# Weight tiles loaded in pairs: one 2 MB transfer into two neighbouring ring slots

**Profile.** One profiled execution on the slowest core, in us unless ns is written; L12 is line 12 of the kernel. 1 busy time (PEld: TensorE's weight loads), 2 busy tenths in 40 slices (PEclk: granted clock), 3 DMA queues, 4 the chain that ended last, 5 costly groups with the idle time before them and its releaser, 6 DMA issues.

```text
span 263.4 us, 2523 instructions
## 1 busy us (share of the span) xinstructions
PE 206.4 (78%) x768; PEld 58.1 (22%) x768; DVE 129.0 (49%) x194; ACT 16.1 (6%) x20; POOL 0.2 (0%) x4
## 2 busy tenths in 40 slices
PE   0575666675842879999999997999778878877993
PEld 0000000000000033343333432222222222222441
DVE  0265645454550531012120123999757777667884
ACT  0000000000000004132142221000000000000000
POOL 0000000000000000000000000000000000000000
PEclk9997775766575559999999999999999999999999
DMA  6999999999999999999999843999999999996786
GB/s 257 427 424 419 425 422 422 419 424 423 422 408 427 410 415 412 415 415 410 413 414 417 358 163 124 379 403 394 419 429 424 430 424 427 425 429 272 308 355 253
DMA packets 16757, 101.81 MB, mean 386 GB/s; under 512 B 1648, under 2 KB 1648, under 8 KB 6896
## 3 DMA queue, kind: packets, MB, share of 16 engines
q1 hardware_dynamic: 13440, 83.89, 77.8%
q10 hardware_dynamic: 3312, 17.85, 16.5%
HBM read 84.95 MB, written 16.78 MB: 386 GB/s over the span
## 4 chain that ended last, share of the span: by engine, by line
DMA 48%; PE 47%; issue 2%; DVE 1%; SPq 1%; DVEq 0%
DMA ring<-wdd 27%; PE main_ps L152 22%; DMA ring<-wdu 21%; PE gen_ps L132 14%; PE main_ps L171 11%; DVE turned L185 1%; SPq L97 0%; DVE x_sb L225 0%; DVE neck L191 0%; SPq L102 0%; SPq L121 0%; DVEq L225 0%; DVEq L191 0%
## 5 line engine op out<-in xcount | busy, mean ns | idle before, releaser
L132 PE MATMUL gen_ps<-ring,small_sb 128*32 128x512 f32 x512 | 89.5, 779 | 51.2 <-DMA ring<-wdd 35.6
L185 DVE STREAM_TRANSPOSE turned<-gen_ps 128x512 f32<-128x512 f32 x64 | 45.9, 717 | 107.0 <-PE gen_ps L132 106.1
L171 PE MATMUL main_ps<-neck,wu 128*128 128x512 f32 x128 | 61.3, 612 | 0.0
L152 PE MATMUL main_ps<-x_sb,neck 128*128 128x512 f32 x128 | 59.1, 616 | 1.6 <-DVE neck L191 1.6
L225 DVE SCALAR_TENSOR_TENSOR x_sb<-main_ps,small_sb,x_sb 128x512 f32 x64 | 45.6, 744 | 1.7
L132 PEld LDWEIGHTS gen_ps<-ring,small_sb 128*32 128x32 f32 x512 | 11.3, 120 | 123.7 <-issue 62.7
L152 PEld LDWEIGHTS main_ps<-x_sb,neck 128*128 128x128 f32 x128 | 24.4, 196 | 37.2 <-issue 33.9
L171 PEld LDWEIGHTS main_ps<-neck,wu 128*128 128x128 f32 x128 | 22.3, 189 | 39.3 <-issue 23.7
L191 DVE SCALAR_TENSOR_TENSOR wu<-turned,base 128x256 f32 x32 | 19.2, 599 | 6.4 <-DVE turned L185 6.4
L191 DVE SCALAR_TENSOR_TENSOR neck<-turned,base 128x256 f32 x32 | 19.1, 596 | 4.9 <-DVE turned L185 4.9
L238 ACT ACTIVATE neck<-main_ps,small_sb 128x512 f32 x16 | 11.0, 687 | 32.7 <-PE main_ps L152 32.6
## 6 DMA issues: line engine op xcount, KB each, us to landing
ring<-wdd SPq DMA_DIRECT2D x32, 1024.0 KB, 7.9
ring<-wdu SPq DMA_DIRECT2D x32, 1024.0 KB, 13.4
x_sb<-x SPq DMA_DIRECT2D x8, 2048.0 KB, 22.3
out<-x_sb ACTq DMA_DIRECT2D x12, 1024.0 KB, 9.0
out<-x_sb ACTq DMA_DIRECT2D x7, 512.0 KB, 2.7
wu<-bases ACTq DMA_DIRECT2D x1, 1024.0 KB, 9.8
out<-x_sb ACTq DMA_DIRECT2D x2, 256.0 KB, 2.9
small_sb<-small ACTq DMA_DIRECT2D x1, 18.5 KB, 5.0
```

Source lines behind the costliest of these rows:

```text
L132: last = nc.tensor.matmul(gen_ps[bank][QUAD * j:QUAD * j + QUAD, :], cond_t, ring[:, slot, j * BANK:(j + 1) * BANK], start=True, stop=True)
L152: last = nc.tensor.matmul(main_ps[b % MAIN_BANKS][:, :], neck[:, b, c * NECK:(c + 1) * NECK], x_sb[:, c, b, :], start=(c == 0), stop=(c == ...
L171: nc.tensor.matmul(main_ps[u % MAIN_BANKS][:, :], wu[:, c % 2, b, :], neck[:, b, :], start=True, stop=True).then_inc(up_done, 1)
L185: nc.vector.transpose(turned[:, bank, :], gen_ps[bank][:, :]).then_inc(gen_turned, 1)
```

**Starting point.**

| | before |
|---|---|
| median of three runs | 264.1 us |
| span of the profiled execution | 263.4 us |
| TensorE matmuls busy | 206.4 us (78%) |
| VectorE busy | 129.0 us (49%) |
| ScalarE busy | 16.1 us (6%) |
| data moved, mean rate | 101.81 MB, 386 GB/s |
| mean granted TensorE clock | 0.888 |

**Reference program.**

```python
# x [16,512,512], h = cond_256 [16,128], Wdd and Wdu [65536,128]
dWd = ((h @ Wdd.T + bdd) * 0.1).reshape(16, 128, 512)
dWu = ((h @ Wdu.T + bdu) * 0.1).reshape(16, 512, 128)
Wd_b, Wu_b = Wd + dWd, Wu + dWu
down = relu(einsum('bld,bnd->bln', x, Wd_b) + bd)
return x + einsum('bln,bdn->bld', down, Wu_b) + bu
```

**Patch.** One transfer now brings two tiles (2 MB, 128 rows of 16 KB) into slots 0 and 1 or slots 2 and 3; there is one semaphore for each two slots, and a refill waits until both tiles of the pair have been used. The arrays in HBM are laid out to match. The x transfers of two steps are issued together ahead of each pair.

```diff
+BOTH = 2
-        tile_loaded = [sem(f"tile_loaded{n}") for n in range(RING)]
+        tile_loaded = [sem(f"tile_loaded{n}") for n in range(RING // BOTH)]
...
-            for s in range(RING):
-                sp.dma_start(ring[:, s, :], wdd[s]).then_inc(tile_loaded[s], 16)
+            def load_both(slot, src):
+                sp.dma_start(ring[:, slot:slot + BOTH, :].rearrange("p s t -> p (s t)"), src)\
+                    .then_inc(tile_loaded[slot // BOTH], 16)
+
+            for s in range(0, RING, BOTH):
+                load_both(s, wdd[s // BOTH])
             with sp.Fori(1, TILES // RING - 1) as i:
-                for s in range(RING):
-                    sp.wait_ge(generated, (i - 1) * RING + (s + 1))
-                    sp.dma_start(ring[:, s, :], wdd[i * RING + s]).then_inc(tile_loaded[s], 16)
+                for s in range(0, RING, BOTH):
+                    sp.wait_ge(generated, (i - 1) * RING + (s + BOTH))
+                    load_both(s, wdd[i * (RING // BOTH) + s // BOTH])
...
-            for k in range(CH_TILES):
-                if k + 1 < BATCH // PAIR:
-                    load_x(k + 1)
-                sp.wait_ge(generated, TILES + k - RING + 1)
-                sp.dma_start(ring[:, k % RING, :], wdu[k]).then_inc(tile_loaded[k % RING], 16)
+            for k in range(0, CH_TILES, BOTH):
+                for n in range(k + 1, min(k + 1 + BOTH, BATCH // PAIR)):
+                    load_x(n)
+                sp.wait_ge(generated, TILES + k - RING + BOTH)
+                load_both(k % RING, wdu[k // BOTH])
...
-                pe.wait_ge(tile_loaded[slot], loads * 16)
+                pe.wait_ge(tile_loaded[slot // BOTH], loads * 16)
```

More of the change, by code:

```diff
@@ L93, in load_x @@
                              x[k]).then_inc(x_loaded[k], 16)
-            for s in range(RING):
-                sp.dma_start(ring[:, s, :], wdd[s]).then_inc(tile_loaded[s], 16)
+            def load_both(slot, src):
[3 more added lines that the diff above has]
+                load_both(s, wdd[s // BOTH])
             with sp.Fori(1, TILES // RING - 1) as i:
-                for s in range(RING):
-                    sp.wait_ge(generated, (i - 1) * RING + (s + 1))
-                    sp.dma_start(ring[:, s, :], wdd[i * RING + s]).then_inc(tile_loaded[s], 16)
+                for s in range(0, RING, BOTH):
+                    sp.wait_ge(generated, (i - 1) * RING + (s + BOTH))
+                    load_both(s, wdd[i * (RING // BOTH) + s // BOTH])
             load_x(0)
-            for t in range(TILES - RING, TILES):
-                sp.wait_ge(generated, t - RING + 1)
-                sp.dma_start(ring[:, t % RING, :], wdd[t]).then_inc(tile_loaded[t % RING], 16)
-            for k in range(CH_TILES):
-                if k + 1 < BATCH // PAIR:
-                    load_x(k + 1)
-                sp.wait_ge(generated, TILES + k - RING + 1)
-                sp.dma_start(ring[:, k % RING, :], wdu[k]).then_inc(tile_loaded[k % RING], 16)
+            for t in range(TILES - RING, TILES, BOTH):
+                sp.wait_ge(generated, t - RING + BOTH)
+                load_both(t % RING, wdd[t // BOTH])
+            for k in range(0, CH_TILES, BOTH):
[3 more added lines that the diff above has]
+                load_both(k % RING, wdu[k // BOTH])
             with sp.Fori(CH_TILES // RING, TILES // RING) as i:
-                for s in range(RING):
-                    sp.wait_ge(generated, i * RING + (TILES - RING + s + 1))
-                    sp.dma_start(ring[:, s, :], wdu[i * RING + s]).then_inc(tile_loaded[s], 16)
+                for s in range(0, RING, BOTH):
+                    sp.wait_ge(generated, i * RING + (TILES - RING + s + BOTH))
+                    load_both(s, wdu[i * (RING // BOTH) + s // BOTH])
         @block.tensor
@@ L247, in _ @@
                     if c == DCH - 2 and b == BATCH - HELD:
-                        act.wait_ge(tile_loaded[RING - 1], 16 * (2 * TILES // RING))
+                        act.wait_ge(tile_loaded[RING // BOTH - 1], 16 * (2 * TILES // RING))
                     store(c, b, GROUP)
@@ L278 @@
     arrays = {
-        "wdd": lay(wdd.reshape(TILES, COND, TILE)),
-        "wdu": lay(wdu.reshape(TILES, COND, TILE)),
+        "wdd": lay(wdd.reshape(TILES // BOTH, BOTH, COND, TILE).transpose(0, 2, 1, 3).reshape(TILES // BOTH, COND, BOTH * TILE)),
+        "wdu": lay(wdu.reshape(TILES // BOTH, BOTH, COND, TILE).transpose(0, 2, 1, 3).reshape(TILES // BOTH, COND, BOTH * TILE)),
         "bases": lay(np.concatenate([bases[0], bases[1], bases[2], bases[3]], axis=1)),
```

**Forecast.** It took DMA transfers to bound both weight-streaming stages and TensorE the down products. Holes, last pairs and a tile loaded late gave +13 us, longer rows -2: 264 + 13 - 2 = 275 us, range 267 to 283.

**Effect.** New time over old: 1.1048, so slower.

The kernel became slower: median 292.2 us (290.55 to 297.04) against 264.1 us, ratio 1.1048 with a 95% interval of 1.0991 to 1.1106. My 275 us had the side right and the size wrong; the time lies above the range. The profiled execution took 290.55 us, with a span of 288.8 us. Some executions come out over 1.5% longer than the fastest of the same kernel: a ratio leaves them out while a time is the median of all, and the profiled executions of rows8k, joint_landing, x_later and third_slot further down are among them, so their stage times are upper ends.

The account below looks back on a forecast made before the run.

Parts of the forecast that it names:

- That bandwidth bounds the first half: First half: the DMA engines set the pace, full at 423 GB/s, about 5.0 us of transfer a pair.
- the protocol with two slots opens a hole in it: First half: new data flows 4.8 to 5.6 us after a pair's landing, while the other pair covers only 5.0.
- The size of the hole: First half: 0 to 0.6 us per pair, say 0.3, for 15 pairs: +4 us.
- Its last pair: End of the first half: the last pair is used whole after landing, one more tile of matmuls, +2.0 us.
- Rows of 16 KB save 1 to 2 us over the 64 MB: All weight transfers: the longer rows may save 1 to 2 us; the sum takes off 2.
- Down products unharmed: Down products: bound by TensorE, so they take no harm from the change.
- Up products +7 us: Second half: one tile fewer loaded beforehand +2.5, final pair landing with its second tile +2.5, holes partly filled by stores +2.
- tile not yet loaded: Before the up products: the ring is full and the DMA idle; with pairs one tile fewer is loaded there, +2.5 us.

Follow-up runs that it names:

- rows8k: The kernel after the change, with each pair still one transfer but in rows of 8 KB; 296.19 us, ratio 1.1104 to the kernel before.
- joint_landing: The kernel before, each slot refilled once used, but a pair's first tile starts only when both tiles have landed; 285.17 us, ratio 1.0683.
- x_later: The kernel after the change, with one of the two x transfers behind the pair instead of ahead of it; 289.06 us, too scattered for a ratio.
- third_slot: The kernel after the change, with three pair slots in the first half, the third in x_sb; 282.06 us, ratio 1.0676 to the kernel before.
- late release alone: The kernel before, single 1 MB tiles, both slots of a pair refilled only after both tiles were used; 275.86 us, ratio 1.0444.

**Why the prediction was wrong.**

The change made the kernel slower, 292.2 us against 264.1. The main cause is that with two slots of 2 MB too few bytes are requested at any time to keep the DMA engines full. This is shown for the first half, 14.7 of the 25.4 us between the profiled executions, in which the kernel only streams weight tiles and generates from them: the stage grew from 94.3 to 109.0 us and its rate fell from 423 to 344 GB/s. With nothing changed but a third slot of 2 MB for this stage, it ended at 94.8 us at 428 to 431 GB/s, and the whole kernel took 282.06 us. For the up products, which lost 9.7 us, the cause stays open.

- **That bandwidth bounds the first half, and that the protocol with two slots opens a hole in it: right.** The prediction had the refill leave 3.1 to 3.9 us after the pair's landing; the matmuls of a pair measured 1.96 us at a granted clock of 1.0 and 3.7 us at 0.5, the lower of TensorE's two levels (2.4 and 1.2 GHz).
- **The size of the hole: wrong, and this is the step that failed.** The prediction priced a landing as 5.0 us of transfer plus 1.5 us of start-up, the latter from a 0.5 MB store, and so a hole of 0.3 us a pair, 4 us in all. (Its terms, 3.1 to 3.9 us until the request and 1.5 us of start-up, add up to 4.6 to 5.4 us and not to the 4.8 to 5.6 us that it used; with them the hole would have come out smaller still.) On the chain that ended last a refill of 2 MB took 7.6 us at the least and up to 9.4 us in the first half, 2.6 to 4.4 us beyond its 5.0 us of transfer. Even with the DMA idle it took 7.75 us (requested at 176.63 us; from 170 to 176.5 us nothing was moved). With 3.7 us of matmuls and two pairs to a round that makes (3.7 + 7.6) / 2 = 5.65 to (3.7 + 9.4) / 2 = 6.55 us a pair; measured are 6.08, where 4.98 had been. The first half lost 14.7 us in place of the 4 + 2 forecast (hole and last pair). Its last pair was priced about right: from the start of the last transfer's matmuls to the first down product went 3.5 us before (90.78 to 94.28 us) and 5.2 us after (103.83 to 109.04 us).
- **Why a landing takes that long** is in part visible. A transfer lands when the last of its 16 parts has, and the trace marks each part. On the chain of the changed kernel the first part of a refill landed 6.7 to 6.9 us after the request in each of the six rounds of the first half that hold no transfer of x, and the last one 0.7 to 2.6 us behind it: that spread is the difference between 7.6 and 9.4 us. Before, first and last part of the weight transfers that landed between 14 and 90 us were 0.62 to 0.65 us apart; after the change 0.7 to 3.4; with the third slot 0.67 to 0.71 again. The Trainium skill, DMA: Bandwidth & Descriptors, section "Why a DMA increments its semaphore by 16 and not by 1", has up to 16 engines that finish a transfer independently; the trace agrees, with these spreads. A wide spread need not cost rate: in the kernel before it was 1.6 to 1.7 us from 104 to 122 us, at 413 GB/s. What makes some parts lag was not tested.
- **How much was queued ahead** can be read from the same chains. When a refill was requested before the change, the transfer ahead of it still had about 7.68 - 2.49 = 5.2 us to go (request to landing, less one tile's share). After the change the request at 39.4 us found about 2.6 us of work left (the other pair went into use at 42.06). With three slots the request at 39.3 us found about 5.9 us: the last pair ahead of it went into use at 45.3 us and this one at 50.20 us, one pair of 4.9 us later. The prediction let the other pair cover 5.0 us against a need of 4.8 to 5.6, which leaves 1.1 to 1.9 us at the request against a start-up of 1.5; even the 2.6 us left here was too little.
- **Either half of the protocol is enough.** Single tiles of 1 MB refilled only when both of a pair were used took 275.86 us; single tiles refilled at once, but used only when both had landed, took 285.17 us. I had expected neither half to cost more than 8 us by itself.
- **Rows of 16 KB save 1 to 2 us over the 64 MB: on the right side, though no row stood behind it.** A pair took 4.90 us with them where the DMA was full, against 4.98 us for two tiles in rows of 8 KB: 0.08 us a pair, about 2.5 us if the DMA were full for all 32. It was not, so the whole saving was not to be had. The rows did not cause the loss: the same pairs in rows of 8 KB took 296.19 us.
- **Down products unharmed: right in size, by luck in part.** They grew by 0.8 us. In this stand a wait of 2.7 us for the first weight pair of the second half, which the change put behind two transfers of x (with one of these moved behind the pair the stage took 67.2 us in place of 70.0), and against it 2.1 us that the kernel before spent on its first two batch elements at a lower clock (9.19 us at a granted clock of 0.77, in place of 7.06 at 1.0) and the kernel after did not.
- **Up products +7 us: near in size, the mechanism not shown.** They grew by 9.7 us. The shortage is mild there: in the first 35 us of the stage the DMA was busy for 99% at 384 GB/s, where it had been full at 406, and in the next 30 us it moved 398 in place of 427. The late release alone had lengthened the stage by 2.3 us, the joint landing alone by 4.4 us. No run gave the second half a third slot, and with one in the first half the up products took longer still, 109.8 us in place of 104.8; so the split of the 9.7 us over hole, tile not yet loaded and last pair stays open.

**What to carry to other kernels.**

Count what is requested ahead of each refill, in us of transfer at the full rate, not the bytes of the buffer: merging four slots into two of twice the size keeps the bytes and takes away the cover, because a request waits for the last use in its slot and a use waits for the last landing. Here cover of 5 us kept the engines full and 2.6 us did not. The Trainium skill, DMA: Bandwidth & Descriptors, section Bandwidth, recommends transfers of 1 MiB or more for at least 75% of peak; no run here streamed the weights in smaller ones. Here tiles of 1 MB, queued deep, already ran at 423 GB/s and pairs of 2 MB with a shallow queue at 344, so depth counted for more than length. Take the cost of a landing from a row of a transfer of that size in that state of the queue, and not from a small store plus the transfer time. The trace of the kernel before had a nearer row: its three refills of 1 MB requested from 153 to 164 us, with the DMA busy for 36% from 150 to 163.5 us, give

```profile
DMA to landing us min/median/max: 4.8/4.8/4.8
```

which is 2.3 us beyond the 2.5 us of transfer, in place of 1.5.

**What the runs showed that I had not expected.**

Two of the four matmuls of a tile take as long as all four: 3.65 us a pair with half of them left out, 3.68 us with all, both at a granted clock of 0.5. They write four different blocks of 32 columns of the array (128*32), so they run beside each other, and leaving two out frees no time. The Trainium skill, TensorEngine Tiling (Array Packing), section Key Properties, says that different tiles can load weights and multiply in parallel; the trace agrees with these two numbers.

The order of a shortage's damage was not as I had reckoned: each slot refilled at once but pairs awaited cost more in the first half (15.4 us, an upper end) than a late refill with tiles used one by one (10.0 us), and more in all (285.17 us against 275.86), although the first keeps requests coming one at a time.
